# Cross attention's query, key and value products: from float32 matmuls to three rounded parts each

**Profile.** How to read it: one execution, slowest core, us unless ns; L and a number is a source line. 1 busy time by engine, 2 the same in 40 slices (tenths; PEclk the granted TensorE clock), 3 DMA queues, 4 the chain that set the end, 5 groups by cost and what they waited for, 6 DMA issues and landing times. The chain is left out here.

```text
span 937.2 us, 15731 instructions; the slowest of 8 cores (928.1 to 937.2 us)
## 1 busy us (share of the span) xinstructions
PE 843.6 (90%) x6228; PEld 515.8 (55%) x6228; DVE 600.1 (64%) x1012; ACT 336.7 (36%) x600; POOL 308.7 (33%) x194
## 2 busy tenths in 40 slices
PE   4999999678888887988999999999999965999997
PEld 3777887455555553434544444444344754676664
DVE  6433300678888861716466877878756629999994
ACT  2232232233333330310156666676764211212211
POOL 3132220444445520420146676666773000000000
PEclk9999999789999999998999999999999986999999
DMA  8111100920000003584270140500303449999941
GB/s 201 63 45 45 45 1 1 247 93 24 26 26 25 25 25 85 182 213 101 82 192 2 33 106 1 129 3 16 123 1 152 171 191 343 344 339 346 348 188 45
DMA packets 30600, 108.47 MB, mean 116 GB/s; under 512 B 7616, under 2 KB 8000, under 8 KB 28480
## 3 DMA queue, kind: packets, MB, share of 16 engines
q1 hardware_dynamic: 30528, 107.47, 36.7%
HBM read 95.53 MB, written 11.67 MB: 114 GB/s over the span
## 5 line engine op out<-in xcount | busy, mean ns | idle before, releaser
L1149 DVE TENSOR_REDUCE c_neg_max<-c_ps_max 128x1 f32<-128x1024 f32 x128 | 150.2, 1216 | 61.2 <-PE c_ps_max L1465 60.7
L1379 ACT ACTIVATE c_pt<-c_ps_s 128x512 f32<-128x512 f32 x256 | 149.9, 597 | 75.9 <-PE c_ps_s L1440 63.9
L1089 POOL TENSOR_TENSOR c_pt_pair<-c_pt 128x2048 f32<-128x2048 f32 x31 | 146.5, 4726 | 54.8 <-ACT c_pt L1379 54.8
L1440 PE MATMUL c_ps_s<-c_qs,c_ks 100*128 100x512 f32 x256 | 108.0, 440 | 2.7 <-ACT c_pt L1379 2.7
L1698 DVE SCALAR_TENSOR_TENSOR tw<-tw,f_g 128x512 f32<-128x512 f32 x128 | 98.6, 771 | 0.3
L1440 PEld LDWEIGHTS c_ps_s<-c_qs,c_ks 100*128 100x128 f32 x256 | 46.3, 189 | 86.4 <-ACT c_pt L1379 80.7
L1465 PE MATMUL c_ps_max<-c_ks,c_qs 98*128 98x512 f32 x256 | 85.2, 421 | 6.9 <-DMA c_qs<-q_hi 3.5
L314 PE MATMUL t_bank<-t_xnt_hi,t_w_hi 128*128 128x512 f32 x192 | 76.7, 400 | 3.6 <-DVE kq L260 2.1
L314 PE MATMUL t_bank<-t_xnt_lo,t_w_hi 128*128 128x512 f32 x192 | 76.1, 396 | 0.0
L314 PE MATMUL t_bank<-t_xnt_hi,t_w_lo 128*128 128x512 f32 x192 | 76.0, 396 | 0.0
L1775 PE MATMUL f_bank<-xnt_hi,f_w_hi 128*128 128x512 f32 x128 | 56.0, 437 | 15.1 <-DVE f_w_lo L1712 15.1
(11 more groups left out here) (221 smaller groups left out, 1459.6 us busy)
## 6 DMA issues: line engine op xcount, KB each, us to landing
tw<-in_tw SPq DMA_DIRECT2D x16, 3456.0 KB, 17.9
t_stage<-in_wqkv SPq DMA_DIRECT2D x12, 512.0 KB, 3.5
c_ks<-k_hi SPq DMA_DIRECT2D x8, 512.0 KB, 8.0
c_qs<-q_hi SPq DMA_DIRECT2D x16, 256.0 KB, 5.3
t_xin<-in_x SPq DMA_DIRECT2D x4, 512.0 KB, 8.4
a_xs<-in_x SPq DMA_DIRECT2D x8, 256.0 KB, 2.7
a_wo_s<-in_wo SPq DMA_DIRECT2D x8, 256.0 KB, 6.7
ahead<-in_ctx_t SPq DMA_DIRECT2D x1, 2048.0 KB, 14.7
```

The lines of the kernel that those rows point to most:

```text
L1089: pool.tensor_tensor(pt_pair[:, n % 2, :, :], pt[:, (i - 1) % 4, :, :], pt[:, i % 4, :, :], ALU.add).then_inc(pair_set, 1)
L1149: dve.tensor_reduce(neg_max[:, g % 2, u:u + 1], ps_max[u % 2][:, :, :].rearrange("p t n -> p (t n)"), AX.X, ALU.max, negate=True).then_inc ...
L1379: act.activation(pt[:, i % 4, h, :], ps_s[h % 2][:, :], ACT.Exp, scale=SCALE).then_inc(exp_set, 1)
L1440: pe.matmul(ps_s[h % 2][:, :], ks[t % KSLOTS][0:ROWS, h, kb * P:(kb + 1) * P], qs[t % QSLOTS][0:ROWS, h, half * QH:(half + 1) * QH], start ...
```

**Old kernel.**

| what | value |
|---|---|
| time, median of 3 runs (lowest, highest) | 937.35 us (936.21, 938.8) |
| profiled execution: its own time | 939.06 us |
| profiled execution: span of the slowest core (all cores) | 937.2 us (928.1 to 937.2) |
| mean granted TensorE clock of that core, share of full speed | 0.968 |
| last output projection of the scan (L737) starts, ends | 353.87, 360.97 us |
| last residual (L559) on VectorE | 361.08 to 361.77 us |
| first product of cross attention (L1420) | 364.95 us |
| first block's scores (L1440) | 477.87 us |

**Reference program.**

```python
def _L0_xattn_ref(q, k, v, mask, W_q, b_q, W_k, b_k, W_v, b_v, W_o, b_o):
    ...
    def proj(x, W, b):
        y = x @ W.T + b
        return y.reshape(B, -1, NUM_HEADS, D_K).transpose(0, 2, 1, 3)
    qh = proj(q, W_q, b_q)
    kh = proj(k, W_k, b_k)
    vh = proj(v, W_v, b_v)
    scores = jnp.einsum('bhqd,bhkd->bhqk', qh, kh) / jnp.sqrt(jnp.float32(D_K))
    m = mask[:, None, None, :]
    scores = jnp.where(m == 0, jnp.float32(NEG_INF), scores)
    attn = jax.nn.softmax(scores, axis=-1)
    context = jnp.einsum('bhqk,bhkd->bhqd', attn, vh)
    context = context.transpose(0, 2, 1, 3).reshape(B, S, D_MODEL)
    return context @ W_o.T + b_o
...
# x: (4, 1024, 512), ctx_1024: (4, 1024, 512), float32; 16 heads of 32
x = x + _L0_attn_ref(_layernorm(x, axis=-1), ...)    # a scan over 16 chunks of 64 tokens, 16 heads
x = x + _L0_xattn_ref(_layernorm(x, axis=-1), ctx_1024, ctx_1024, mask_BxS2_if1, ...)
x = x + _L0_ffn_ref(_layernorm(x, axis=-1), ...)     # gated by a router, feed-forward of 2048
```

**Patch.**

- The 24 products are made of twelve rounded matmuls instead of four float32 ones. ScalarE makes the high parts of context and weights at the end of the scan (20 copies); VectorE makes the low parts of the context and of the key weights there, GpSimd those of the query and value weights at the start of cross attention.
- The first four tiles of `x1` are loaded again, and normalised, before the scan's block ends; the mask is loaded and the mask constants are set there too. The last output projection writes to another PSUM bank and no longer waits for the residual before it.
- The transposed `x1` is split into a high and a low part (ScalarE, VectorE).
- The order is key tile 0, query tile 0 first half, the other keys, query tile 0 second half, values, the other queries. Score units stand two after each value product and after each late query product.
- The sync engine sends the constant rows of slot 0 alone first, stores the first three results, loads key tile 0 and the first queries, then stores the rest. Key tile 1 and the constant rows of slot 1 are loaded after the last product, as their place in SBUF now holds rounded weights.

```diff
+        def y_bank(k):
+
+            return ps_y[:, :] if k < TILES - 1 else grad[:, 0, :]
...
+        KT, WIDTH = DIM // P, ctx_parts[0].shape[-1]
+        PARTED = [(ahead[0], ctx_parts, t, slice(h * WIDTH // 2, (h + 1) * WIDTH // 2)) for t in range(KT) for h in range(2)]
+        PARTED += [(ahead[1], wk_parts, t, slice(0, DIM)) for t in range(KT)]
+        CONTEXT, FIRST_PARTS = 2 * KT, 3
...
+                if k == XT:
+                    sp.wait_ge(o_mm, NQ * 3 * NCH // 4)
+                    for r in range(2):
+                        sp.wait_ge(x1_stored[r], 16 * XT // 2)
+                    sp.dma_start(xh[:, :, :], x1[0:XT * P, :].rearrange("(u p) d -> p u d", p=P)).then_inc(xh_in, 16)
+                    sp.dma_start(mask_s[:, :], mask[0, :].unsqueeze(0).broadcast_to([P, S])).then_inc(mask_in, 16)
+            sp.wait_ge(mask_in, 16)
             for r in range(2):
                 sp.wait_ge(x1_stored[r], 16 * (TILES // 2))
...
+            pool.wait_ge(mval_set, len(masks_of))
+            pool.wait_ge(ln_chain, 3)
+            pool.tensor_tensor(rstd[:, :], var_eps[:, :], neghalf[:, :], ALU.pow).then_inc(rstd_set, 1)
...
             def residual(k):
                 dve.wait_ge(x_in[k % 2], 16 * (k // 2) + 16)
                 dve.wait_ge(y_mm, k + 1)
-                dve.tensor_tensor(xs[:, k % 2, :], ps_y[:, :], xs[:, k % 2, :], ALU.add).then_inc(x1_set, 1)
+                dve.tensor_tensor(xs[:, k % 2, :], y_bank(k), xs[:, k % 2, :], ALU.add).then_inc(x1_set, 1)
...
-            for k in range((NCH - 4) // 2, TILES):
-                residual(k)
+            for i, (of, (hi, lo), t, n) in enumerate(PARTED[:CONTEXT]):
+                dve.wait_ge(parts_hi, i + 1)
+                dve.tensor_tensor(lo[:, t, n], of[:, t, n], hi[:, t, n].bitcast(F32), ALU.subtract).then_inc(parts_set, 1)
+                if i == CONTEXT - 2:
+                    residual(TILES - 2)
+            dve.wait_ge(xh_in, 16)
+            moments_of(dve, 0, lambda u: xh[:, u, :], XT, DIM, stats, moments, mean[:, :], var_eps[:, :], stats_set, ln_chain)
+            dve.wait_ge(parts_hi, CONTEXT + KT)
+            dve.tensor_tensor(wk_parts[1][:, :, :], ahead[1][:, :, :], wk_parts[0][:, :, :].bitcast(F32), ALU.subtract
+                              ).then_inc(parts_set, 1)
+            residual(TILES - 1)
+            dve.wait_ge(rstd_set, 1)
+            for u in range(XT):
+                i = dve.tensor_scalar(xh[:, u, :], xh[:, u, :], mean[:, u:u + 1], rstd[:, u:u + 1], ALU.subtract, ALU.mult)
+            i.then_inc(xn_set, 1)
+            dve.wait_ge(xn_set, 1)
...
+            def parts_high(pieces):
+                for of, (hi, _), t, n in pieces:
+                    act.wait_ge(ahead_in, 16 * len(ahead))
+                    act.activation(hi[:, t, n], of[:, t, n], ACT.Copy).then_inc(parts_hi, 1)
...
+                if c == NCH - 1:
+                    parts_high(PARTED[:FIRST_PARTS])
+            parts_high(PARTED[FIRST_PARTS:])
+            for of, (hi, _) in ((ahead[3], wq_parts), (ahead[2], wv_parts)):
+                for t in range(KT):
+                    act.activation(hi[:, t, :], of[:, t, :], ACT.Copy).then_inc(parts_hi, 1)
+            act.wait_ge(parts_set, CONTEXT + 1)
...
-                    wait(pe, x1_set, k)
-                i = pe.matmul(ps_y[:, :], o_s[:, k % OB, j, :], wo_s[:, j // 2, j % 2, :], start=j == 0, stop=j == NJ - 1)
+                    wait(pe, x1_set, k if k < TILES - 1 else k - 1)
+                    if k == TILES - 1:
+                        pe.wait_ge(w_set, LEARNING)
+                i = pe.matmul(y_bank(k), o_s[:, k % OB, j, :], wo_s[:, j // 2, j % 2, :], start=j == 0, stop=j == NJ - 1)
                 if j == NJ - 1:
...
-    PRODUCTS = ([("k", t, h) for t in range(NTILE) for h in range(NG)] + [("q", 0, h) for h in range(NG)]
-                + [("v", i, 0) for i in range(KB)] + [("q", t, h) for t in range(1, NTILE) for h in range(NG)])
-    UNITS_AFTER = (0, 0, 3, 3, 3, 3, 2, 2)
+    wv_s, (wv_hi, wv_lo), wq_s, (wq_hi, wq_lo) = ahead[2], wv_parts, ahead[3], wq_parts
+
+    PRODUCTS = ([("k", 0, 0), ("k", 0, 1), ("q", 0, 0)] + [("k", t, h) for t in range(1, NTILE) for h in range(NG)]
+                + [("q", 0, 1)] + [("v", i, 0) for i in range(KB)] + [("q", t, h) for t in range(1, NTILE) for h in range(NG)])
+    SECOND_HALF_AT, TURN_AT = 6, 18
+    UNITS_AFTER = {**{i: (0, 2) for i in range(10, 18)}, **{i: (1, 2) for i in range(19, 24)}}
...
-        xin, xnt = at("xin", 36864, [P, NG, TT, DIM]), at("xnt", 40960, [P, KT, S])
+        xin = at("xin", 38912, [P, TT, DIM])
+        xnt_in_hi, xnt_in_lo = at("xnt_in_hi", 40960, [P, KT, S], F32R), at("xnt_in_lo", 36864, [P, TILES, KT, P], F32R)
...
-            sp.dma_start(mask_i[:, :], mask[0, :].unsqueeze(0).broadcast_to([P, S])).then_inc(m_in, 16)
+            sp.dma_start(xin[:, :, :], x1[0, QH:S, :].rearrange("(u p) d -> p u d", p=P)).then_inc(x_in, 16)
             sp.dma_start(bk_s[:, :], bk).then_inc(consts_in, 16)
-            for g in range(NG):
-                sp.dma_start(xin[:, g, :, :], x1[0, g * QH:(g + 1) * QH, :].rearrange("(u p) d -> p u d", p=P)
-                             ).then_inc(x_in[g], 16)
             for of, from_ in ((bq_s, bq), (bv_s, bv.unsqueeze(0).broadcast_to([P, DIM]))):
                 sp.dma_start(of[:, :], from_).then_inc(others_in, 16)
             sp.wait_ge(rows_set, 1)
-            for i in range(QSLOTS):
-                constant_query_rows(i)
-                constant_key_rows(i)
-            stores(range(6))
+            constant_query_rows(0)
+            constant_key_rows(0)
+            stores(range(3))
             load_keys(0, first_in)
-            stores(range(6, 9))
             load_queries(0, 0, first_in)
-            stores(range(9, 10))
+            stores(range(3, 10))
             load_queries(0, 1, second_in)
-            load_keys(1, k_in[1])
-            stores(range(10, 11))
             maximum_rows(0)
-            stores(range(11, 12))
+            stores(range(10, 12))
+            sp.wait_ge(out_mm, 10 + KB)
             for half in range(NG):
                 load_queries(1, half, q_in[1])
-            stores(range(12, len(JOBS)))
+            stores(range(12, len(JOBS) - 1))
+            sp.wait_ge(out_mm, len(PRODUCTS))
+            load_keys(1, k_in[1])
+            constant_key_rows(1)
+            constant_query_rows(1)
+            stores(range(len(JOBS) - 1, len(JOBS)))
             load_keys(2, k_in[2])
             constant_key_rows(2)
             maximum_rows(1)
...
-            pool.affine_select(out=ident[:, :], in_=ident[:, :], compare_op=ALU.not_equal, fill=1.0,
-                               base=0, pattern=[[-1, P]], channel_multiplier=1).then_inc(consts_set, 1)
-            low_parts(range(1))
+            pool.tensor_tensor(wq_lo[:, :, :], wq_s[:, :, :], wq_hi[:, :, :].bitcast(F32), ALU.subtract).then_inc(wq_set, 1)
+            low_parts(range(3))
+            pool.wait_ge(consts_set, 2)
             norm_scale(0)
-            low_parts(range(1, 3))
-            norm_scale(1)
+            pool.tensor_tensor(wv_lo[:, :, :], wv_s[:, :, :], wv_hi[:, :, :].bitcast(F32), ALU.subtract).then_inc(wv_set, 1)
             low_parts(range(3, len(JOBS)))
...
+            def transposed_lo(tiles):
+                for u in tiles:
+                    dve.wait_ge(xt_hi_set, u + 1)
+                    dve.tensor_tensor(xnt_in_lo[:, u, :, :], max_bank[u % 4].rearrange("p (t n) -> p t n", t=KT),
+                                      xnt_in_hi[:, :, u * P:(u + 1) * P].bitcast(F32), ALU.subtract).then_inc(xt_set, 1)
+
             dve.memset(neg_max[:, :, :], 0.0).then_inc(max_clear, 1)
-            dve.wait_ge(m_in, 16)
-            dve.tensor_scalar(mask_f[:, :], mask_i[:, :], 0.0, None, ALU.not_equal).then_inc(mask_set, 1)
-            dve.wait_ge(consts_in, 16)
+            dve.tensor_scalar(mask_f[:, :], mask_s[:, :], 0.0, None, ALU.not_equal).then_inc(mask_set, 1)
             dve.wait_ge(mask_set, 1)
-            dve.wait_ge(mval_set, 8)
             dve.tensor_scalar(rows_s[mrows, :], mask_f[mrows, :], neg_mval[mrows, :], mval[mrows, :],
                               ALU.mult, ALU.add).then_inc(rows_set, 1)
-            keys(range(1))
-            dve.wait_ge(x_in[0], 16)
-            moments_set(0, lambda u: xin[:, 0, u, :])
-            keys(range(1, 2))
-            normalised(0)
-            keys(range(2, 3))
-            dve.wait_ge(x_in[1], 16)
-            moments_set(1, lambda u: xin[:, 1, u, :])
-            keys(range(3, 4))
-            normalised(1)
-            keys(range(4, 8))
-            dve.wait_ge(others_in, 32)
+            transposed_lo(range(TT))
+            dve.wait_ge(consts_in, 16)
             dve.wait_ge(max_clear, 1)
-            u = 0
-            for i in range(KB):
-                values(10 + i)
-                for _ in range(UNITS_AFTER[i]):
-                    maximum(0, u)
-                    u += 1
```

(141 more changed lines are left out.)

83 lines of the change are left out of this document (34 added, 49 removed).

**Estimate beforehand.** The prediction took TensorE to bound the kernel where the change acts, from first product to first probability block. Its terms, -17 - 3.5 - 5 + 1 + 3, gave about -22 us: 915.5 us, range 908 to 926.

**Effect.** Run time went down by 2.2%.

The changed kernel takes 917.65 us in the median beside 937.12 us for the kernel before: 19.5 us less, a ratio of 0.978 with a 95% interval of 0.977 to 0.979. The prediction was 915.5 us with a range of 908 to 926. Some executions, of this and of other kernels, were disturbed and ran several per cent longer; ratios leave them out, and where one shifts a median the other times are given instead. The profiled execution took 917.48 us, and its slowest core spans 915.3 us.

What follows compares the result with a forecast made beforehand.

Steps and rivals of the forecast that it cites:

- both prices: Cross attention's 24 products on TensorE: 3.43 us each in float32, 2.72 us in twelve rounded parts, so 17 us off.
- The query load's wait: TensorE's 3.5 us wait for the query load should vanish, as query product 0 moves from place 9 to place 3.
- About 5 us of starts and short stops: Before the scores: earlier normalisation of four tiles, and moments and mask no longer delaying key evacuations, save about 5 us more.
- The parts in the scan's tail: ScalarE's copies and VectorE's subtractions fall mostly in idle time, 349.7 to 361 us; the last normalisation costs about 1 us.
- 3 us for key tile 1 and the store queue: Key tile 1, loaded after the last product, is needed in the fourth block; stores queue behind key loads: 3 us allowed.

**Why the prediction was right, and where its sum was not.**

**Main cause: the products are cheaper on the engine that bounds the stage.** A float32 product of cross attention cost TensorE 3.43 us and one of twelve rounded matmuls costs 2.72 us, 17 us over 24 products. With the changed kernel's products put back to float32 matmuls, and all else left, the time went from a ratio of 0.978 to 0.994 of the kernel before: 14.8 us of the 20.5 us that the ratio stands for. Against a second set of runs of the changed kernel (0.982) it is 11 us, so 11 to 15 us. In the stretch from first product to first scores it is 14.45 us; most of the rest of the 17 us is hidden, as TensorE's wait for the normalised tiles fell from 2.9 to 0.6 us. The prediction took both prices from the spacing of weight loads in the trace of before, and both held. The cheaper product is not the only large cause. With the old order of products, load and score units put back and products still in three parts, the kernel took 932.7 us, 15 us more, and the stretch 12.4 us more. The two effects can each be that large although the kernel gained 19.5 us, since the blocks behind gave some of it back. The time of a matmul record was no use for this: it is 0.39 us in rounded form against a spacing of 0.227 us, since matmuls overlap.

**The query load's wait.** The prediction let 3.5 us vanish as query product 0 moves from place 9 to place 3. It did vanish, on all cores (0.7 to 6.4 us before, 3.35 us on the median core). The term was too small, for what comes with such a wait was missed: TensorE's clock. In the kernel before, on the slowest core, 5 us windows around the wait that ended at 420.4 us (each engine's busy us and count, then the granted clock, DMA share, GB/s):

```profile
415.00:420.00 5.00, 1.93 (x5) 0.57 (x3) 0.69 (x1) 0.00 (x0) 0.00 (x0) 1.00 0.88 223
420.00:425.00 5.00, 4.15 (x8) 2.53 (x9) 3.17 (x3) 0.00 (x0) 0.00 (x0) 0.53 0.40 91
425.00:430.00 5.00, 5.00 (x11) 2.13 (x10) 1.23 (x3) 0.00 (x0) 0.00 (x0) 0.78 0.98 221
```

TensorE worked 1.93 of 5 us, and then the granted clock lay near its lower level (1.2 of 2.4 GHz) for most of the next 5 us and part of those behind. By the clock column this lost 3.45 us ((1 - 0.53) x 5 + (1 - 0.78) x 5) on top of the wait. By the same reckoning from 410 us on, the losses of the eight cores were 0 to 5.2 us, 3.4 us in the median; the core that lost nothing had waited only 0.7 us. A fall at the stage's start, behind the wait of 4 us, is there on all cores in both kernels. Between it and the scores six of eight cores of the changed kernel show none; their longest wait there is 2.9 us. The Trainium skill, "TensorE: Matmul & The Clock Gate", section "HAM oscillation — how this bites in real kernels", says that a wait for a DMA can throttle the engine again, so that the work behind it starts at the low clock; the rows above agree.

**"About 5 us of starts and short stops".** The prediction let these go because the first four tiles were normalised ahead of the stage and VectorE's moments and mask no longer held up the key evacuations. The size was near, the reasons were not, so that was luck: lost clock and maxima gave 6.8 us, and a new wait took 2.9 us. The start of the stage kept its wait of 4 us. VectorE's moments and mask weren't what could be saved: TensorE waited for VectorE only in four stops of at most 1.0 us for the maxima, 3.4 us in all, where three score units stood one behind the other on two pairs of banks, so that the third waited until VectorE had read the first (1.216 us). The prediction's reading of the list of waits left these stops out. They went with two units behind each product. With the old order and the old placing of units put back, and products still in three parts, the stretch from first product to first scores took 95.85 us instead of 83.5: maxima 3.4 to 3.8 us, query wait 1.6 to 4.3 us, 1.1 us more for the normalised tiles, and 4.3 us of lost clock. A new wait of 2.9 us stands against this gain, which the prediction did not have: TensorE waits for the second four normalised tiles. VectorE needed 7.13 us for them while GpSimd ran a 4.6 us subtraction; with that subtraction moved away it needed 2.91 us and the wait was gone. The Trainium skill, "SBUF — State Buffer", section "Who interferes with whom", says that a `tensor_scalar` in a 2-port mode and a GpSimd operation hold each other off for a whole instruction; the rows agree: the subtraction ended 4.53 us after the four tiles had begun, and 2.60 us of their 7.13 us lay behind it, near the 2.91 us.

The corrected sum of the stage, medians: products -17.0, query wait -3.35, its clock -3.4, maxima -3.4, wait for tiles +2.9, together -24.25; measured from the last output projection to the first scores: -24.6 us. The prediction had -25.5 us for it (-17 - 3.5 - 5). As medians of different cores are added, the last half microsecond means nothing.

**The parts in the scan's tail.** The prediction held that ScalarE and VectorE were idle from 349.7 us on, so that making the parts is covered and only the last normalisation costs about 1 us. It cost nothing that can be told: the gap between TensorE's last output projection and its next work is 4.3 us against 4.0, and the scan itself got 1.2 us shorter, as the last projection no longer waits 0.9 us for the residual before it.

**3 us for key tile 1 and the store queue.** The prediction allowed 3 us because key tile 1 is loaded after the last product, shortly before the fourth block needs it, and stores queue behind key loads. The mechanism was right, and the size fair for the median core, whose blocks took 3.5 us more. For the slowest core, which sets the time, it was half of what was measured: 6.65 us. This is the term that was mis-sized. The maxima cost 1.0 to 2.0 us on seven cores, behind a key load issued later than before; with the maxima sent first this wait was 0 on every core. The rows behind key tile 1 cost 0 to 2.8 us, and 0 to 5.2 us when the changed kernel was run again. What is left is for the most part the clock. On the slowest core (core 4) the two waits sum to 3.2 us, and the clock fell behind them (windows as above):

```profile
475.00:480.00 5.00, 3.04 (x18) 1.06 (x20) 2.33 (x2) 2.11 (x5) 2.00 (x1) 1.00 0.01 3
480.00:485.00 5.00, 5.00 (x23) 2.35 (x15) 2.45 (x2) 2.17 (x4) 2.54 (x1) 0.56 0.00 0
485.00:490.00 5.00, 5.00 (x25) 2.29 (x17) 2.36 (x2) 2.28 (x4) 0.00 (x0) 0.75 0.01 2
```

By the clock column that is 3.45 us. In the kernel before no core shows a fall in the first 100 us of the blocks. A second fall lies near the blocks' end, here on core 0 of the changed kernel, some 210 us behind the first scores, and worth 1.7 us:

```profile
655.00:660.00 5.00, 3.32 (x16) 0.96 (x13) 0.00 (x0) 1.78 (x4) 5.00 (x3) 0.81 0.01 3
660.00:665.00 5.00, 5.00 (x23) 3.15 (x22) 1.04 (x1) 2.91 (x5) 3.47 (x1) 0.85 0.00 0
```

It is there on six of eight cores of the changed kernel, on three of the kernel before, and on four when the changed kernel was run again. That the change brings it is not shown; in this pair of traces it makes up about 1.5 us of the median core's 3.5 us.

The prediction's 915.5 us lies 2.15 us under the measured time. By medians of the cores the stretches sum to -22.3 us (-1.2 - 24.6 + 3.5), near the prediction's -22; by the slowest core of each trace it is -1.2 - 25.4 + 6.65, about -20 us, near the 19.5 us measured. (The two traced spans differ by 21.9 us; the other 2 us lie ahead of the scan's first output projection.) So the sum took the wait behind key tile 1 as a fixed amount, where it differs by core and execution, brings a fall of the clock with it, and counts on the slowest core.

**What bounds it now.** Key tile 1 can't be loaded before the last product, as its place holds rounded weights, and the fourth block needs it some 13 us after the first scores begin. So what is won in the products can be paid back there. GpSimd's subtraction moved away made the products 2.9 us shorter and the kernel no faster (0.978), with a wait of 1.0 to 7.3 us in the fourth block and 3.4 us of lost clock beside it on seven of eight cores, 5.1 us on the eighth. With the load of key tile 1 left out as well, so that the scores of tile 1 read key tile 0, the kernel took 912.31 us (0.9715), against 921.27 us of the changed kernel on the same chip. Why the load lands later when the products are shorter (median 12 to 14.5 us on most cores, instead of 8.1 to 11.3) stays open. A place for key tile 1 that is free earlier was not tried.

**What to carry to other kernels.**

Price a change of matmul format from the spacing of weight loads in a stretch that already uses it, and check that the engine rarely waits in the stage; then the term holds nearly whole. When a wait of some microseconds on TensorE goes or comes, add the clock: here the granted clock in the windows behind it showed about as much lost time as the wait. When a buffer's new use pushes a load behind the last compute step, its wait is a range by core and execution, the slowest core's is what counts, and gains ahead of it may only lengthen it.

**What the runs showed of the hardware.**

- VectorE's `TENSOR_SCALAR` (float32, SBUF to SBUF) for 4 tiles took 7.13 us beside GpSimd's 4.60 us `TENSOR_TENSOR`, 2.91 us without it but with a 1.29 us one of GpSimd alongside, and 1.91 us in the scan's tail with GpSimd idle. A one-off of 4 partitions took 4.91 us beside GpSimd's 4.97 us operation in the changed kernel and 0.82 us in the kernel before; GpSimd's operations were hardly longer for it.
- Query waits of 1.8 to 6.4 us on seven cores of the kernel before were each followed by a fall of the granted clock, which lost 1.7 to 5.2 us more. The one core with a wait of 0.7 us lost nothing. The changed kernel's wait of 2.9 us had a fall behind it on two of eight cores. With GpSimd's subtraction moved, waits of 1.0 to 7.3 us in the fourth block (with 2.0 us for the maxima behind the shortest) went with a loss of 3.4 us on seven cores and 5.1 us on the eighth.
- The same kernel had a ratio of 0.978 (0.977 to 0.979) in one set of runs and 0.982 (0.980 to 0.984) in another. The products took the same (83.5 and 83.75 us); the wait behind a late 1.5 MB load was 0 to 2.8 us by core in the first trace and 0 to 5.2 us in the second.
